# Three-layer MLP: unrolled stream of uneven groups against loops over four ring slots

### What is the reference?

```python
h1 = jax.nn.relu(jnp.dot(x, W1.T) + b1)
h2 = jax.nn.relu(jnp.dot(h1, W2.T) + b2)
out = jnp.dot(h2, Wout.T) + bout
```

### Which lines change?

All groups have 3 tiles, so there are 32 of them, in 8 rounds of 4 slots; both rings have 4 slots. Each engine runs rounds 0 to 7 (TensorE) or 1 to 7 (VectorE, ScalarE) in a hardware loop with four slots written out in its body, SyncE rounds 2 to 7. Semaphore targets and the column of `low_sums` are computed from the loop's register. The first block brings only W1 of group 0; x of the first and of the last group comes in two pieces (1 tile, 2 tiles). The constants come behind the last x, b2 by its own small transfer on ScalarE's queue, and the ones are made on VectorE. The last two groups are no longer multiplied half by half together: the halves alternate inside each piece. The fallback is a loop too, on one slot.

```diff
-SIZES = [1, 2, 2] + [3] * 29 + [2, 1, 1]
-RAW_RING = 8
-READY_RING = 6
+T = 3
+RING = 4
+    groups = xw.shape[0] - 1
+    rounds = groups // RING
+    PIECES = [(0, 1), (1, T - 1)]
...
 @block.sync
-            for b in range(groups + 1):
-                if b >= RAW_RING:
-                    was = b - RAW_RING
-                    sp.wait_ge(w_lo_ready, was + 1)
-                    if was > 0:
-                        sp.wait_ge(x_rounded, first_tile[was])
-                        sp.wait_ge(x_checked, was)
-                sp.dma_start(raw_block(b), dram_block(b)).then_inc(landed[b % RAW_RING], 16)
-                if b == 4:
-                    sp.dma_start(held[:], consts).then_inc(consts_landed, 16)
+            def free(r, s):
+                b = (r - 1) * RING + s
+                sp.wait_ge(w_lo_ready, b + 1)
+                if not (isinstance(r, int) and (r, s) == (1, 0)):
+                    sp.wait_ge(x_checked, b)
+            def load(r, s):
+                sp.dma_start(raw[:, s, :], xw[r * RING + s]).then_inc(landed[s], 16)
+            sp.dma_start(raw_w(0), xw[0][:, XC:]).then_inc(landed[0], 16)
+            sp.dma_start(raw_x(1, 0, 1), xw[1][:, 0:NB]).then_inc(first_x_landed, 16)
+            sp.dma_start(raw[:, 1, NB:], xw[1][:, NB:]).then_inc(landed[1], 16)
+            for s in range(2, RING):
+                load(0, s)
+            for s in range(RING):
+                free(1, s)
+                load(1, s)
+            with sp.Fori(2, rounds) as r:
+                for s in range(RING):
+                    free(r, s)
+                    load(r, s)
+            free(rounds, 0)
+            sp.dma_start(raw_x(0, 0, 1), xw[groups][:, 0:NB]).then_inc(last_x_landed, 16)
+            sp.dma_start(raw_x(0, 1, T - 1), xw[groups][:, NB:XC]).then_inc(landed[0], 16)
+            sp.dma_start(held[:], consts).then_inc(consts_landed, 16)
...
 @block.tensor
-            def multiply(g):
-                for t0, n in pieces(g):
-                    pe.wait_ge(x_rounded, first_tile[g] + t0 + n)
+            def multiply(r, s):
+                for k, (t0, n) in enumerate(PIECES):
+                    pe.wait_ge(x_pieces_rounded, r * (RING * len(PIECES)) + (s * len(PIECES) + k + 1))
                     for m in range(halves):
                         for t in range(t0, t0 + n):
-                            if (t0 + n, m, t) == (SIZES[g], halves - 1, t0 + n - 1):
-                                pe.wait_ge(w_lo_ready, g + 2)
-                            last = add_tile(g, t, m)
-                last.then_inc(group_summed, 1)
+                            for w in (w_lo, w_hi):
+                                last = nc.tensor.matmul(h1_ps[:, m, :], half(w, s, t, m),
+                                                        x_r[:, s, t * NB:(t + 1) * NB], start=False, stop=False,
+                                                        skip_group_check=True)
+                        if k == len(PIECES) - 1:
+                            last.then_inc(groups_summed[m], 1)
-            pe.wait_ge(w_lo_ready, 1)
-            for g in range(groups - 2):
-                multiply(g)
-                if g == OPEN_H2_AFTER:
-                    pe.wait_ge(consts_landed, 16)
-                    open_h2()
-            multiply_last_two()
+            pe.wait_ge(ones_set, 1)
+            pe.wait_ge(b2_landed, 16)
+            open_h2()
+            with pe.Fori(0, rounds) as r:
+                for s in range(RING):
+                    multiply(r, s)
+            pe.wait_ge(consts_landed, 16)
             second_layer(1)
...
 @block.vector
+            def take(r, s):
+                dve.wait_ge(landed[s], r * 16 + 16)
+                for k in range(len(PIECES)):
+                    round_piece(s, k)
+                rest_of_w(r, s)
+            rest_of_w(0, 0)
+            dve.wait_ge(first_x_landed, 16)
+            round_piece(1, 0)
+            dve.wait_ge(landed[1], 16)
+            round_piece(1, 1)
+            rest_of_w(0, 1)
+            for s in range(2, RING):
+                take(0, s)
+            with dve.Fori(1, rounds) as r:
+                for s in range(RING):
+                    take(r, s)
...
 @block.scalar
+            def take(r, s):
+                act.wait_ge(landed[s], r * 16 + 16)
+                if not (isinstance(r, int) and r == 0):
+                    act.wait_ge(groups_summed[halves - 1], r * RING + (s - (RING - 1)))
+                top_of_w(s)
+                check_x(r, s)
...
+            with act.Fori(1, rounds) as r:
+                for s in range(RING):
+                    take(r, s)
```

More of the change, by code:

```diff
@@ L20, with bass_three_layer_mlp @@
 AX_X = mybir.AxisListType.X
[L23 to L29, removed]
+def bass_three_layer_mlp(nc: bass.Bass, xw, b2_row, consts, out, H1, H2):
+    groups = xw.shape[0] - 1
+    rounds = groups // RING
     halves = H1 // P
@@ L32, in bass_three_layer_mlp @@
     blocks = NB // P
[L33 to L44, removed]
+    XC = T * NB
+    PIECES = [(0, 1), (1, T - 1)]
     with ExitStack() as ctx:
@@ L54, in sem @@
             return ctx.enter_context(nc.semaphore(name))
[L56 to L61, removed]
+        raw = sb("raw", [P, RING, T * (NB + H1)])
+        x_r = sb("x_r", [P, RING, T * NB], F32R)
+        w_hi = sb("w_hi", [P, RING, T * H1], F32R)
+        w_lo = sb("w_lo", [P, RING, T * H1], F32R)
+        low_copy = sb("low_copy", [P, RING, T * NB], BF16)
         low_sums = sb("low_sums", [P, groups])
@@ L65, in bass_three_layer_mlp @@
         zeros = sb("zeros", [P, NB], BF16)
+        ones = sb("ones", [P, P])
         table_warm = sb("table_warm", [P, 1])
+        b2_sb = sb("b2_sb", [1, blocks, HE])
         held = sb("held", [P, consts.shape[1]])
@@ L74, in bass_three_layer_mlp @@
         inexact_ps = psum("inexact_ps", [1, 1])
[L76 to L89, removed]
+        b1_sb = held[:, 0:halves]
+        w2_sb = held[:, halves:halves + halves * HE].rearrange("p (m h) -> p m h", m=halves)
+        wout_sb = held[:, halves + halves * HE:].rearrange("p (j h) -> p j h", j=blocks)
+        landed = [sem(f"landed{s}") for s in range(RING)]
+        first_x_landed = sem("first_x_landed")
+        last_x_landed = sem("last_x_landed")
+        b2_landed = sem("b2_landed")
         consts_landed = sem("consts_landed")
         zeros_set = sem("zeros_set")
-        x_rounded = sem("x_rounded")
+        ones_set = sem("ones_set")
+        x_pieces_rounded = sem("x_pieces_rounded")
         w_hi_ready = sem("w_hi_ready")
@@ L95, in bass_three_layer_mlp @@
         x_checked = sem("x_checked")
-        group_summed = sem("group_summed")
-        half_summed = [sem(f"half_summed{m}") for m in range(halves)]
+        groups_summed = [sem(f"groups_summed{m}") for m in range(halves)]
         h1_ready = [sem(f"h1_ready{m}") for m in range(halves)]
@@ L105, in bass_three_layer_mlp, with slot_of, raw_x, raw_w @@
         inexact_ready = sem("inexact_ready")
-        g_landed = [sem(f"g_landed{s}") for s in range(RAW_RING)]
-        g_group_summed = sem("g_group_summed")
-        g_half_summed = [sem(f"g_half_summed{m}") for m in range(halves)]
+        g_free = sem("g_free")
+        g_landed = sem("g_landed")
+        g_summed = sem("g_summed")
         block = ctx.enter_context(nc.Block())
[L113 to L141, removed]
+        def slot_of(s, back):
+            return (s - back) % RING
+        def raw_x(s, t, n):
+            return raw[:, s, t * NB:(t + n) * NB]
+        def raw_w(s):
+            return raw[:, s, XC:]
+        def half(tensor, s, t, m, at=0):
+            return tensor[:, s, at + t * H1 + m * P:at + t * H1 + (m + 1) * P]
         def inexact_flag(eng):
@@ L164, in _ @@
             with sp.If(inexact_flag(sp) != 0):
[L165 to L168, removed]
+                with sp.Fori(0, groups) as g:
+                    sp.wait_ge(g_free, 1)
+                    sp.sem_inc(g_free, -1)
+                    sp.dma_start(raw_w(0), xw[g][:, XC:]).then_inc(g_landed, 16)
+                    sp.dma_start(raw_x(0, 0, T), xw[g + 1][:, 0:XC]).then_inc(g_landed, 16)
                 sp.wait_ge(out_stored, 16)
@@ L178, in open_sums @@
                 for m in range(halves):
-                    nc.tensor.matmul(h1_ps[:, m, :], zeros[:, 0:P], zeros[:], start=True, stop=False,
-                                     skip_group_check=True)
+                    last = nc.tensor.matmul(h1_ps[:, m, :], zeros[:, 0:P], zeros[:], start=True, stop=False,
+                                            skip_group_check=True)
+                return last
             def add_nothing():
@@ L185, in add_nothing @@
                                      skip_group_check=True)
[L187 to L191, removed]
-            def multiply(g):
-                for t0, n in pieces(g):
-                    pe.wait_ge(x_rounded, first_tile[g] + t0 + n)
+            def multiply(r, s):
+                for k, (t0, n) in enumerate(PIECES):
```

(126 more changed lines are left out.)

### Where does the old version spend its time?

One profiled execution on the slowest core, in us unless ns is written; L12 is line 12 of the kernel. 1 busy time (PEld: TensorE's weight loads), 2 busy tenths in 40 slices (PEclk: granted clock), 3 DMA queues, 4 the chain that ended last, 5 costly groups with the idle time before them and its releaser, 6 DMA issues.

```text
span 106.8 us, 1209 instructions
## 1 busy us (share of the span) xinstructions
PE 97.6 (91%) x414; PEld 74.0 (69%) x414; DVE 63.6 (60%) x109; ACT 77.1 (72%) x108; POOL 0.2 (0%) x4
## 2 busy tenths in 40 slices
PE   5999789999969999999999999999999999999700
PEld 2266467788848887777777887777787777887600
DVE  1376646666557666666666666667777777760500
ACT  5378668888658888888888888888888888993000
POOL 0000000000000000000000000000000000000000
PEclk9999999999999999999999999999999999999975
DMA  3999999999999999999999999999999999600010
GB/s 83 393 411 420 431 421 435 421 428 421 417 428 414 432 421 418 432 421 414 428 421 414 427 425 411 439 418 414 435 421 414 432 419 399 268 8 0 0 10 0
DMA packets 5479, 38.08 MB, mean 357 GB/s; under 512 B 736, under 2 KB 992, under 8 KB 1760
## 3 DMA queue, kind: packets, MB, share of 16 engines
q1 hardware_dynamic: 5472, 37.99, 85.9%
HBM read 37.98 MB, written 0.00 MB: 356 GB/s over the span
## 4 chain that ended last, share of the span: by engine, by line
PE 65%; DMA 25%; ACT 2%; DVE 1%; SPq 1%; issue 0%
PE h_ps L189 63%; DMA raw<-xw 25%; PE h_ps L224 2%; ACT low_copy L323 1%; SPq L157 1%; ACT w_hi L318 1%; DVE x_r L270 0%; DVE products L286 0%; DVE y L291 0%; DVE inexact L304 0%; SPq L156 0%
## 5 line engine op out<-in xcount | busy, mean ns | idle before, releaser
L189 PE MATMUL h_ps<-x_r,w_lo 128*128 128x512 f32 x192 | 77.0, 401 | 2.0 <-DVE x_r L270 1.9
L189 PE MATMUL h_ps<-x_r,w_hi 128*128 128x512 f32 x192 | 75.4, 393 | 0.0
L270 DVE CAST x_r<-raw 128x1024 fp32r<-128x1024 f32 (+1 forms) x67 | 33.4, 539 | 30.0 <-DMA raw<-xw 30.0
L323 ACT ACTIVATE low_copy<-raw 128x1536 bf16<-128x1536 uint16 (+2 forms) x35 | 47.5, 1358 | 0.0
L189 PEld LDWEIGHTS h_ps<-x_r,w_lo 128*128 128x128 f32 x192 | 36.2, 189 | 15.7 <-DVE x_r L270 7.4
L318 ACT ACTIVATE w_hi<-raw 128x768 fp32r<-128x768 f32 (+2 forms) x35 | 27.7, 792 | 19.2 <-DMA raw<-xw 19.2
L189 PEld LDWEIGHTS h_ps<-x_r,w_hi 128*128 128x128 f32 x192 | 36.4, 189 | 6.8
L274 DVE TENSOR_TENSOR w_lo<-raw,w_hi 128x768 fp32r<-128x768 f32 (+2 forms) x35 | 30.9, 884 | 3.2 <-ACT w_hi L318 3.0
L323 ACT ACTIVATION_READ_ACCUMULATOR low_copy<-raw 128x1 f32 x35 | 6.5, 187 | 0.0
L184 PE MATMUL h_ps<-zeros 128*128 128x512 bf16 x8 | 3.6, 634 | 0.0
L184 PEld LDWEIGHTS h_ps<-zeros 128*128 128x128 bf16 x8 | 1.2, 151 | 2.2 <-issue 2.2
(11 more groups left out here) (10 smaller groups left out, 1.8 us busy)
## 6 DMA issues: line engine op xcount, KB each, us to landing
raw<-xw SPq DMA_DIRECT2D x28, 1152.0 KB, 19.9
raw<-xw SPq DMA_DIRECT2D x1, 1024.0 KB, 19.6
raw<-xw SPq DMA_DIRECT2D x1, 896.0 KB, 6.7
raw<-xw SPq DMA_DIRECT2D x1, 768.0 KB, 5.0
raw<-xw SPq DMA_DIRECT2D x1, 640.0 KB, 18.4
raw<-xw SPq DMA_DIRECT2D x1, 512.0 KB, 3.6
raw<-xw SPq DMA_DIRECT2D x1, 384.0 KB, 16.5
raw<-xw SPq DMA_DIRECT2D x1, 256.0 KB, 14.4
```

The costliest lines, as they stand in the source:

```text
L189: last = nc.tensor.matmul(h1_ps[:, m, :], ready_w_half(w, g, t, m), ready_x(g, t, 1), start=False, stop=False, skip_group_check=True)
L270: nc.vector.tensor_copy(ready_x(g, t, n), raw_x(g, t, n)).then_inc(x_rounded, n)
L323: nc.scalar.activation(low_copy[:, (g + 1) % RAW_RING, 0:n * NB], low, ACT.Copy, accum_out=low_sums[:, g:g + 1]).then_inc(x_checked, 1)
```

### How fast was the old version?

| what | value |
|---|---|
| median of 3 runs | 108.57 us (108.46 to 108.73) |
| the profiled execution: own time, span | 108.55 us, 106.8 us |
| PE busy, share of span, instructions | 97.6 us, 91%, 414 |
| ACT / DVE busy | 77.1 us / 63.6 us |
| bytes moved, mean rate over the span | 38.08 MB, 357 GB/s |
| chain that ended last | PE 65%, DMA 25%, ACT 2%, DVE 1%, SPq 1% |

### What did the forecast say?

The prediction took TensorE, once caught up with a stream about as fast, as the limit. From 108.57 us it took 2.2 us for the earlier first layer and added 1.2 us for loop costs: 107.6 us, range 105.5 to 111.0 us.

### Did it help?

The kernel now needs 5.0% less time.

The changed kernel takes 103.25 us against 108.65 us: the ratio is 0.950, 95% interval 0.947 to 0.953. (Two of its four executions, at 104.8 and 105.4 us, were in a slower state and are left out of both figures; with them the median is 104.03 us.) The profiled execution took 103.26 us with a span of 101.1 us.

The account below looks back on a forecast made before the run.

Parts of the forecast that it names:

- TensorE limits the kernel at 0.232 us a matmul once it has caught up, and the stream is about as fast: First layer before: 292 unbroken matmuls from 31.00 us, 2.78 us per 3 tiles; a block takes 2.80 us at 422 GB/s.
- The fourth tile starts near 10.2 us and the first layer ends at 96.5 us, 2.2 us sooner: TensorE's first layer: from 10.2 us, 93 tiles at 4 x 0.232 us end at 96.5 us instead of 98.71 us.
- Four slots are enough, and the coarser end is covered: Ring: 3 blocks in flight are 8.4 us; last x lands near 92.8 us, still covered by matmuls.
- Seven turns of the loop and 64 waits against register values cost TensorE 1.2 us: TensorE's loop: nine steps a turn at hand-off cost make 2.5 us in all if none hides; half taken, 1.2 us.
- the slower way that was feared: TensorE's loop: each turn stops it about 0.6 us, 2.6 us more in all, 111.2 us; chance of slower 0.35.
- Nothing changes behind the first layer: From the first layer's end to the kernel's end: the forecast's sum has no term for this stretch.

### Why was the prediction wrong?

**Main cause of the outcome.** The kernel became 5% faster mostly because its code became short, in two places. (1) At the end, TensorE jumps over the fallback. Written out, the fallback made all engines wait 2.9 us for TensorE's sequencer, and meanwhile 16 KB and 8 KB of instructions travelled; as a loop, 0.2 us. With the fallback alone written out again, on TensorE and SyncE, the changed kernel took 107.9 us, close to the 108.79 us of the kernel before on the same chip; with the fallback alone cut to 3 of its 35 groups, the rest left out, the kernel before took 105.82 us. So the length is shown to be the cause; that the time goes into fetching is argued, from the packets, which come and go with the wait. (2) In mid-stream, TensorE's unrolled main program was fetched in 16 KB packets by the same DMA engines that carry the data, and with the first one, at 28 us, a block landed 1.57 us late (4.36 us after the last instead of 2.79 us). With TensorE's loop alone written out, the changed kernel had three such packets and a late block with the first of them again, and its first layer ended at 98.12 us instead of 96.99 us. Of the whole 5.4 us, the fallback's length is worth 2.7 us, that packet 1.1 to 1.6 us, the constants in front of an early block up to 0.6 us, and 0.9 us is an earlier landing of the store of y, whose cause is open.

Point by point:

- *TensorE limits the kernel at 0.232 us a matmul once it has caught up, and the stream is about as fast.* The numbers held, the limit did not: 86.54 us for 372 matmuls is 0.2326 us each, and the stream ran at 423 GB/s, which is 2.79 us for a group of 12 matmuls. But the stream sets this pace. TensorE's weight loads waited for the cast of x 32 times in the changed kernel (us in total, times, longest us):

```profile
PEld h_ps L176 <- DVE x_r L233: 7.3, 32, 0.8
```

  Where TensorE had fallen behind the stream it was faster: with the main path written out it took 2.72 us for every group between 18 and 89 us. A chain piece without a break, as the 67.71 us in the kernel before, does not show that its engine is the limit. This is also why a late block stays to the end: in the five profiles of the changed kernel and its variants the first layer ends 4.38 to 4.43 us after the last cast of x starts.
- *The fourth tile starts near 10.2 us and the first layer ends at 96.5 us, 2.2 us sooner.* Held as numbers: 10.13 us and 96.67 us, 2.04 us sooner. That was in good part luck. The forecast simply let TensorE run from 10.2 us without a break, and put the 2.2 us down to the group sizes and the constants; of the two late blocks of the kernel before, the constants travel in front of the one that came 3.38 us after the last (0.59 us over the rule). The other, larger 1.57 us came with the instruction packet, which the forecast did not have.
- *Four slots are enough, and the coarser end is covered.* Held: a block took 8.6 us from issue to landing, none came late, and the chain shows TensorE at work until 96.67 us without a break.
- *Seven turns of the loop and 64 waits against register values cost TensorE 1.2 us.* This step failed: the term was mis-sized, it measured nothing. With the fallback alone written out again, TensorE had fallen behind the stream and ran at its own pace, its loop in place. Its matmuls (start us, us) at the turn into the second round, which is at 20.13 us:

```profile
19.68 0.39 PE L176 MATMUL h_ps<-x_r,w_lo 128*128 128x512 f32 x1
19.91 0.39 PE L176 MATMUL h_ps<-x_r,w_hi 128*128 128x512 f32 x1
20.13 0.39 PE L176 MATMUL h_ps<-x_r,w_lo 128*128 128x512 f32 x1
```

  The turn is 0.22 us from start to start, like any other step, and a group with a turn takes 2.72 us like one without. Writing the main path out won no time: 104.54 us. Nor did a turn stop TensorE for 0.6 us, the slower way that was feared.
- *Nothing changes behind the first layer.* This step failed too, and cost most. It was not said but assumed, as the sum had no term for it. It measured 3.64 us less, of which 2.7 us are the jump over the long fallback. The chain of the kernel before ends with this piece (start us, us, what), and its span is 106.8 us; those 5.5 us were in view and were not asked about.

```profile
101.27 0.05 DVE inexact L304
```

With the terms as measured the sum is 108.57 - 2.04 + 0.06 - 3.64 = 102.95 us; the rest to 103.25 us is that an execution's own time exceeds its span by 2.1 us after and 1.8 us before.

The Trainium skill, page "Runtime: NRT & Kernel Launch", section "Instruction fetch mechanics", says that instructions are refilled in 16 KiB blocks over a DMA queue of the sequencer's own, and that a taken branch whose target lies outside the pages held must wait for a DMA of the target page. The traces agree: 16 KB packets on queue 8, and the 2.9 us wait. The same section calls the cost of crossing a block mostly hidden. With TensorE's loop alone written out, that was so for two of the three packets (57 and 88 us); with the first, at 27.8 us, it was not, and there the measurement decides: TensorE went 1.41 us from one matmul's start to the next.

Of the 3.64 us at the end, 2.7 us are the fallback's length. The other 0.9 us is the store of y, which lands 1.4 us after its issue instead of 2.4 us. Its 144 packets travel between 0.8 and 1.1 us after the issue in both kernels, so the difference lies behind them. That is not the fallback and not the main loops (1.4 us also with either written out), nor the place of the constants (2.3 us in the kernel before with them last). What it is was not tried.

### What carries over to other kernels?

Read the stretch between the chain's last piece and the end of the span, and ask who meets whom there: code that never runs still costs when an engine must jump over it. In a kernel that lives on the DMA stream, count instruction packets among the data and look for a block that lands late beside one; not every packet costs, here only the first did. A loop on TensorE removed the packets here, and a loop in the fallback the wait at the end, with no cost at a turn. Before calling an engine the limit, look for a stretch where it had fallen behind, and read its own pace there. And give a term of zero in the sum a row of its own before calling it zero.

### What did the runs show of the hardware?

A late block's lateness stays: after 4.36 us in the kernel before the next blocks come at the usual distance (30.52, 33.15 us). But it does not add up: where the second block had landed 2.4 us late (9.33 us instead of 6.92 us), a 16 KB packet near 30 us made no block late, while without that early delay it cost 1.2 us (4.02 against 2.79 us). With 0.8 us lost at the start (the kernel before with its constants last, third block at 7.44 us instead of 6.66 us) the packet cost 0.6 us (3.41 against 2.79 us). The two behave like delays side by side, of which only the longer counts; which of the 16 DMA engines carried what was not looked at, so the cause stays open. The second block's landing itself varies from one execution to the next, between 6.9 and 9.3 us in the profiles of kernels with the same start.

In two profiled executions the granted clock fell early on. Where the second block came 2.4 us late, TensorE had stood 2.60 us waiting for it, and in the window from 9 to 15 us the granted clock was 0.50 (the third figure from the end), the lower of its two levels, 1.2 and 2.4 GHz; matmuls started 0.43 us apart instead of 0.23 us. In the other, with the second block 1.0 us late, TensorE had stood 1.13 us, and from 8 to 12 us the clock was 0.57 on average. The window of the first:

```profile
9.00:15.00 6.00, 4.99 (x12) 3.92 (x13) 3.73 (x6) 4.80 (x7) 0.00 (x0) 0.50 1.01 422
```

There it left no mark on the end: TensorE, behind the stream after that, took 2.72 us a group where blocks came every 2.79 us, and its first layer ended 4.43 us after the start of the last cast, against 4.40 us in the changed kernel.
